# A thirteenth unit returned by an adding scatter in a mixture-of-experts block on one core

### What is the reference?

```python
topk_w, topk_idx = jax.lax.top_k(scores, cap)
x_tok = jnp.take_along_axis(hidden_states[:, None, :, :], topk_idx[..., None], axis=2)
g = jnp.einsum('becd,efd->becf', x_tok, Wg)
u = jnp.einsum('becd,efd->becf', x_tok, Wu)
h = gelu(g) * u
eo = jnp.einsum('becf,edf->becd', h, Wd) * topk_w[..., None]
flat = flat.at[flat_idx].add(eo.reshape(-1, d))
out = flat.reshape(b, s, d)
...
x = x + gb * (out + shared)
```

### What was edited?

Unit 27 is added to the units that go back by a scatter. It is the seventh of batch 1; batch 0 has six.

```diff
 ORDER = [(e, b) for e in range(E - 2) for b in range(B)] + [(E - 2, 0), (E - 1, 0), (E - 2, 1), (E - 1, 1)]
 
-SCATTERED = (0, 3, 4, 7, 10, 11, 14, 17, 18, 21, 24, 25)
+SCATTERED = (0, 3, 4, 7, 10, 11, 14, 17, 18, 21, 24, 25, 27)
```

### Where does the old version spend its time?

One profiled execution on the slowest core, in us unless ns is written; L12 is line 12 of the kernel. 1 busy time (PEld: TensorE's weight loads), 2 busy tenths in 40 slices (PEclk: granted clock), 3 DMA queues, 4 the chain that ended last, 5 costly groups with the idle time before them and its releaser, 6 DMA issues.

```text
span 157.6 us, 2758 instructions
## 1 busy us (share of the span) xinstructions
PE 147.9 (94%) x916; PEld 112.2 (71%) x916; DVE 103.7 (66%) x352; ACT 72.6 (46%) x168; POOL 81.2 (52%) x86
## 2 busy tenths in 40 slices
PE   6989999999798999999999999999999999999990
PEld 2557877998565544444348999989999999889860
DVE  3498556589866899999855727455572845394772
ACT  3437522243569776200375545445453635445420
POOL 0085086020240867800377878787877878785000
PEclk9999999999999999999999999999999999999999
DMA  4999100024082300010022455554655556334826
GB/s 132 322 382 395 40 4 0 0 67 133 12 253 72 33 4 0 0 19 2 4 66 66 137 138 145 139 163 79 210 89 159 138 128 144 125 58 54 243 82 189
DMA packets 18609, 17.43 MB, mean 111 GB/s; under 512 B 3474, under 2 KB 15380, under 8 KB 18596
## 3 DMA queue, kind: packets, MB, share of 16 engines
q1 hardware_dynamic: 15812, 14.04, 28.9%
q0 software_dynamic: 2784, 3.22, 11.8%
HBM read 13.19 MB, written 4.06 MB: 110 GB/s over the span
## 4 chain that ended last, share of the span: by engine, by line
PE 69%; DVE 8%; POOL 5%; DMA 5%; ACT 5%; issue 4%; DVEq 0%; SPq 0%; POOLq 0%; ACTq 0%
PE psum L1250 14%; PE psum L1274 9%; PE psum L1263 8%; PE psum L1095 7%; PE psum L1099 4%; PE psum L1004 3%; DMA early_sb<-in_early 3%; POOL base_rows L447 3%; DMA xe<-xhat_rows,chosen_row 2%; PE psum L996 2%; PE psum L1012 2%; PE psum L1024 2%; PE psum L1032 2%; PE psum L1057 2%; POOL xe L437 2%
## 5 line engine op out<-in xcount | busy, mean ns | idle before, releaser
L437 POOL DMA_INDIRECT xe<-xhat_rows,chosen_row x32 | 33.0, 1032 | 19.6 <-DVE chosen_row L879 10.2
L1250 PE MATMUL psum<-xeT,wring 128*128 128x128 f32 x256 | 33.8, 275 | 0.0
L1250 PEld LDWEIGHTS psum<-xeT,wring 128*128 128x128 f32 x256 | 31.2, 192 | 1.4
L919 DVE TENSOR_TENSOR hid_e<-gelu_e,psum 128x256 f32<-128x256 f32 x32 | 13.4, 420 | 26.7 <-ACT gelu_e L584 26.2
L447 POOL DMA_INDIRECT base_rows<-weighed,chosen_row x12 | 20.9, 1743 | 3.7 <-issue 2.7
L579 ACT ACTIVATE xeT<-psum,mod,scale_b 128x128 f32<-128x128 f32 x32 | 14.6, 455 | 16.8 <-PE psum L1244 16.8
L1263 PE MATMUL psum<-wring,hid_e 128*128 128x128 f32 x128 | 20.5, 283 | 0.0
L584 ACT ACTIVATE gelu_e<-psum 128x256 f32<-128x256 f32 x32 | 12.3, 384 | 13.6 <-PE psum L1250 13.6
L1263 PEld LDWEIGHTS psum<-wring,hid_e 128*128 128x128 f32 x128 | 16.8, 191 | 1.4 <-DVE hid_e L919 0.6
L1274 PE MATMUL psum<-back,eo_hi 128*128 128x512 f32 x40 | 17.5, 436 | 0.0
L1274 PE MATMUL psum<-back,eo_lo 128*128 128x512 f32 x40 | 15.8, 394 | 0.0
(11 more groups left out here) (163 smaller groups left out, 256.8 us busy)
## 6 DMA issues: line engine op xcount, KB each, us to landing
wring<-in_wexp SPq DMA_DIRECT2D x16, 384.0 KB, 3.3
x_sb<-in_x SPq DMA_DIRECT2D x4, 256.0 KB, 4.9
base_rows<-xg SPq DMA_DIRECT2D x4, 256.0 KB, 2.8
xhat_rows<-xhat SPq DMA_DIRECT2D x4, 256.0 KB, 2.4
xhat<-base_rows SPq DMA_DIRECT2D x4, 256.0 KB, 3.8
out_y<-x_sb SPq DMA_DIRECT2D x4, 256.0 KB, 2.5
iota_sb<-in_iota SPq DMA_DIRECT2D x1, 512.0 KB, 7.3
xe<-xhat_rows,chosen_row POOLq DMA_INDIRECT x32, 3.0
```

The source lines that it names most:

```text
L437: pool.indirect_dma_start(out=xe[:, i % XSLOTS, :], out_offset=None, in_=xhat_rows[b], in_offset=bass.IndirectOffsetOnAxis(ap=chosen_row[: ...
L919: dve.tensor_tensor(hid_e[:, i % GSLOTS, :, :], gelu_e[:, i % GSLOTS, :, :], tiled(gu_ps[i % 2][:, F:2 * F]), op=ALU.mult).then_inc(hid_do ...
L1250: last = pe.matmul(gu_ps[i % 2][:, j * P:(j + 1) * P], wring[:, w_slot(i), j * P:(j + 1) * P], xeT[:, i % GSLOTS, :], start=True, stop=True)
```

### How long did it take before?

| | |
|---|---|
| time, median of 3 runs | 159.03 us (157.89 to 161.11) |
| profiled execution: its own time | 159.38 us |
| profiled execution: span | 157.6 us |
| PE (matmul) busy | 147.9 us, 94% |
| DVE busy | 103.7 us, 66% |
| POOL busy | 81.2 us, 52% |
| ACT busy | 72.6 us, 46% |
| chain that ended last | PE 69%, DVE 8%, POOL 5%, DMA 5%, ACT 5%, issue 4% |

### What was predicted before the run?

TensorE bounds the last units; its 0.9 us gain is given back waiting for unit 27's scatter and batch 1's reads, moving the end about +0.4 us (-0.4 to +0.9). Forecast 159.4 us, range 158.2 to 160.8.

### What happened to the run time?

The edit saved 0.65% of the run time.

| | before | after |
|---|---|---|
| time, median of 20 runs | 159.09 us (157.85 to 162.54) | 158.43 us (157.05 to 162.03) |
| ratio | | 0.9935 (95% interval 0.9907 to 0.9963) |
| profiled execution: its own time | 159.38 us | 157.98 us |
| profiled execution: span | 157.6 us | 156.2 us |

The kernel became a little faster, by about 0.65%, which is 1.0 us with an interval from 0.6 to 1.5 us. Medians are over all runs and ratios over the fast ones alone, so the two need not agree to the last tenth.

A forecast was written before the change was run, and what follows sets the result against it.

The forecast's parts named there:

- the gain is given back: At the closing additions, the wait for TensorE becomes one for scatter and reads; the end moves about +0.4 us.
- TensorE gains "almost 0.9 us": Without unit 27's four products, 0.93 us, TensorE reaches batch 1's closing transposes at about 151.6 us, not 152.48.
- the end would wait for the new scatter and its reads: Batch 1's reads, behind unit 27's scatter, land at 153.9 and 154.3 us; the last addition runs from about 154.3.
- The reads of batch 1's base rows: Two reads after unit 27's scatter, starting at about 150.1 and 150.5 us, at 3.8 us each; edges 3.0 and 4.3.
- The start: GpSimd begins unit 25's scatter at 142.62 us; it lands after about 3.6 us, at 146.2.
- the scatter: Unit 27's scatter waits for unit 25's, begins at about 146.5 us and lands 3.5 us later, at 150.0.
- The rival, that transfers crowd each other: Scatter, reads and first two outputs crowd the transfer queues, 3 us longer: about 162.4 us; slower by over 2% 0.04.
- the slack is used up: Batch 1's reads landed by 151.0 us, over 2 us before they are wanted; the change spends that slack.

### Why was the prediction wrong?

The prediction foresaw no change that counts, with the end about 0.4 us later: TensorE would gain almost 0.9 us by losing unit 27's products, but the last addition would then wait for unit 27's scatter and the reads behind it, and the gain would be given back. The kernel became faster, 158.43 us against 159.09, ratio 0.9935 (0.9907 to 0.9963). The step that failed is "the gain is given back". That the time lies in the stated range of 158.2 to 160.8 us does not bear that step out. The change is small: a second series of runs of the changed kernel gave 0.9976 (0.9924 to 1.0028), which holds this gain and also none.

**The main cause.** Unit 27's way back no longer takes TensorE's time. From unit 30's transpose to the closing transposes of batch 1 TensorE took 10.99 us before and 10.24 after. With the four products of 512 columns put back on TensorE alone, and mask, high part and scatter left as in the changed kernel, it took 10.92 us and the kernel ran at 1.002 (0.9971 to 1.0069) of the time before. In all the profiles without the products it took 10.17 to 10.24 us, whatever the scatters did.

**That TensorE gains "almost 0.9 us": right in kind, 0.75 measured.** The four products were 0.93 us of the chain. With them gone the next unit's step, from unit 31's transpose to its gate products, took 2.55 us (142.37 to 144.92), against 2.38 before (143.93 to 146.31). In the changed kernel's timeline, unit 29's down products start just after VectorE has read unit 28's output (142.97 + 0.35 us) out of the part of PSUM that they write:

```profile
142.97 0.35 DVE L928 SCALAR_TENSOR_TENSOR eo_lo<-psum,xe,eo_hi 128x128 fp32r<-128x128 f32 x1
...
143.47 0.68 PE L1263 MATMUL psum<-wring,hid_e 128*128 128x128 f32 x4
...
144.92 1.05 PE L1250 MATMUL psum<-xeT,wring 128*128 128x128 f32 x8
```

The products had covered that round trip. This reading of the 0.17 us is argued from the trace; no run isolates it.

**That the end would wait for the new scatter and its reads: the chain was drawn right, the terms were mis-sized.** The prediction had the last addition 12.8 us after unit 30's transpose; it came after 11.62 us, when TensorE and VectorE were ready for it. Two terms make up most of the 1.2 us.

- The reads of batch 1's base rows. They were entered at 3.8 us, the median of the four reads of the kernel before, of which batch 1's two had taken 3.9 and 4.3 us. Behind a seventh scatter these start some 3 us later against unit 30's transpose (7.9 us after it, before 4.8) and took 2.9 and 3.3 us: the second took 0.5 us less than forecast. The prediction named 3.0 us only as the edge of its range. Every profile with a seventh scatter shows it: the second read took 3.2 to 3.5 us. Why they took longer before stays open. There they were issued while batch 0's were still arriving, but so they were in the changed kernel with unit 27's scatter left out, and took 3.1 and 3.5 us.
- The start. Unit 25's scatter, from which the chain hangs, began 1.13 us after unit 30's transpose in the trace before and 0.54 us after it in the trace of the change: 0.6 us. The prediction took 1.13 as given; over the profiles of all eight runs it lies between 0.54 and 1.25, and the first profile of the changed kernel has the smallest, so that the reads landed just in time there was in part luck: in the profile of the second series the scatter began 0.79 us after the transpose, and the last addition waited 0.22 us. What sets the start stays open. The one cause tried, unit 27's mask, which stretched a gather from 0.94 to 1.31 us, is not needed: with that mask alone put back the kernel stayed at 0.9958 (0.9917 to 1.0000), with no wait for a read.

The term that it sized right is the scatter: from the start of unit 25's to the landing of unit 27's it forecast 7.4 us, and 7.3 were measured.

**The rival, that transfers crowd each other, did not show in the changed kernel.** A loss by a late scatter showed elsewhere. With a seventh scatter added to the kernel before, products left in, the kernel was slower by 1.05% (0.46 to 1.65%); in its profile unit 25's scatter took 5.1 us to land and the additions waited 1.43 us. In two profiles of the changed kernel it landed in 3.4 and 3.8 us, and the last addition waited 0.0 and 0.2 us. Leaving the new scatter out of the changed kernel gave 0.995 (0.9899 to 1.0001), no faster. What makes that landing long stays open, crowding included: in both profiles with 5.1 us its issue was long (1.96 and 2.02 us, with a mask inside it) and ended 0.5 to 0.6 us after batch 0's reads had been issued, against 0.0 to 0.2 us in the other six. These two also had the lowest mean granted clock of the eight, 0.970 and 0.954, though TensorE's stretch ran at 1.00 in both. No run changed one of these alone.

That the slack is used up is shown: with one scatter more behind the new one VectorE waited 6.01 us for the reads ahead of the last additions, and the kernel took 1.0207 (1.0133 to 1.0282) of the time before.

### What carries over to other kernels?

Moving work from the engine that sets the pace to one with slack is worth what it took on that engine's chain, here 0.75 of 0.93 us, until the other chain ends last; work out when that one ends with the range of its terms, not with their medians: the same two reads took 3.9 and 4.3 us in one kernel and 2.9 and 3.3 in the other, where a median of 3.8 had been entered. Compare two traces from a mark just ahead of the change, since their starts alone may differ by more than the change is worth. Here the thirteenth scatter fits and one more on the same batch does not.

### What did the runs show of the hardware?

A mask of 128 x 1024 on VectorE (0.74 us) can stretch an indirect transfer's issue on GpSimd, and where it falls decides by how much. A gather's issue took 0.94 to 1.00 us alone. With a mask that began 0.1 us into the issue it took 0.99 us, from 0.21 us in 1.06, from 0.31 us in 1.17 and from 0.45 us in 1.31: the last three ended 0.11 to 0.12 us behind their mask. A scatter's issue took 1.56 to 1.63 us alone and no longer with a mask that began up to 0.45 us in. With one that began 1.1 to 1.2 us in it took 1.93 to 2.02 us and ended 0.08 to 0.09 us behind the mask. The Trainium skill, "SBUF — State Buffer", section "SBUF: two separate sides", says that the two engines share a pair of ports under an exclusive lock, and that GpSimd cannot write its descriptors while VectorE runs an operation that uses both ports. These traces agree for a mask that ends near or behind the usual end of the issue, as the issue then ends just behind the mask; a mask that ended about 0.4 us before a scatter's usual end cost it nothing.

Batch 1's two reads of 256 KB took 2.8 to 2.9 and 3.2 to 3.5 us to land in the six profiles with a seventh scatter, where batch 0's two had landed. With batch 0's still arriving they took 3.9 and 4.3 us in the kernel before, and 3.1 and 3.5 us in the changed kernel without unit 27's scatter. Batch 0's own two, issued while unit 25's scatter was under way, took 2.6 to 3.7 and 3.6 to 4.3 us. Adding scatters that wait for each other follow at 3.6 to 4.1 us, and at 5.4 where one took 5.1 us to land.
